# A graph network on one core: attention scores of tiles 0 to 3 moved behind the last attention product, and two chunks of a score row moved and spread together

### What does this kernel compute?

```python
# layer 3, two steps (s = 0, 1)
A = _adj_from_feats(Xa, W1, W2, W3)     # softmax over the kept logits (top p = 0.9)
Xf = R @ Xf
Xa = A @ Xa                             # the attention product
Z = Z + (Xf @ U1s[s] + Xa @ U2s[s])
...
x = x + (layernorm(X + Z) * gamma + beta)
# layer 4, eight heads
Wh = jnp.einsum('nf,hfd->hnd', x, W)    # x is relu(layernorm(x)) here
e_src = jnp.einsum('hnd,hd->hn', Wh, a1)
e_dst = jnp.einsum('hnd,hd->hn', Wh, a2)
e = leaky_relu(e_src[:, :, None] + e_dst[:, None, :], 0.2)
e = jnp.where(adj[None] > 0, e, NEG)
att = softmax(e, axis=-1)
h = elu(jnp.einsum('hnm,hmd->hnd', att, Wh))
...                                     # and an MLP of four products
```

### What was edited?

The scores of tiles 0 to 3, with their transposes (turn_h4) and the transposed scores (turn_ed), move from inside attention(1, 9) and attention(1, 10) to behind the last attention product, ahead of and between those of tiles 4 to 7. ScalarE's copies follow in its own order. The first two chunks of the row, columns 0 to 1023, are copied by one keep_ed(0, CUT) instead of two, behind the scores of tile 7, and spread_ed(0) stands next to spread_ed(1). The counts of the semaphores ed_turned and ed_row follow. What is computed stays the same.

```diff
--- before.py
+++ after.py
@@ -280,7 +280,6 @@
     G2_KEPT = [22, 27, 32, 37, 42, 47, 52, 57, 63, 68, 73]
     TURN_LATER = (1,)
     WA_KEPT = 81
-    LATE_TURNS = range(0, 4)
     P_ADDED = ([9, 10, 11, 12, 13, 14, 14, 15, 15.25, 16, 16], [8, 10, 11, 13, 14, 16, 16.5, 17.5, 19, 20.5, 21.5])
     PAIR = 2
     TRIALS = ROUNDS * PAIR
@@ -371,7 +370,7 @@
                 e.dma_start(PT[t % 2], ins["adjT_rows"][t * P:(t + 1) * P, :]).then_inc(S[f"row{t % 2}_in"], 16)
             load_mask_t(0)
             load_mask_t(1)
-            e.wait_ge(S["ed_row"], 3)
+            e.wait_ge(S["ed_row"], 2)
             e.dma_start(rows_dram[0:8, :], QKT[0:8, :]).then_inc(S["rows_out"], 16)
             e.wait_ge(S["rows_out"], 16)
             e.dma_start(DB[1], rows_dram[1:2, 0:N].to_broadcast([P, N])).then_inc(S["db1_in"], 16)
@@ -803,7 +802,7 @@
                 e.activation(both[:, first:last, :].rearrange("p t j -> p (t j)"), score_cols(first, last), ACT.Copy).then_inc(S["scores_kept"], 1)
 
             def keep_ed(first, last):
-                e.wait_ge(S["ed_turned"], 1 + (first > 0) + (first >= CUT))
+                e.wait_ge(S["ed_turned"], 1 + (first >= CUT))
                 e.activation(QKT[0:8, first:last], ps[0:8, 1536 + first:1536 + last], ACT.Copy).then_inc(S["ed_row"], 1)
 
             def keep_wh(t):
@@ -822,27 +821,26 @@
             masks(7, NT)
             turned(1, 9)
             h4(0, 0, 4)
-            for t in LATE_TURNS:
-                keep_h4(t)
-            keep_scores(0, 4)
             turned(1, 10)
             root_of(3, 4)
             root_of(2, 7)
             h4(1, 4, 7)
-            keep_ed(0, 512)
             root_of(2, 7)
             root_of(1, 9)
             h4(2, 7, 9)
+            for t in range(0, 4):
+                keep_h4(t)
+            root_of(1, 9)
+            keep_scores(0, 4)
             keep_h4(4)
             keep_h4(5)
-            keep_h4(6)
-            root_of(1, 9)
-            keep_h4(7)
             root_of(1, 10)
             h4(3, 9, 10)
+            keep_h4(6)
+            keep_h4(7)
             keep_scores(4, 8)
             keep_h4(8)
-            keep_ed(512, CUT)
+            keep_ed(0, CUT)
             root_of(1, 10)
             keep_h4(9)
             keep_scores(8, 10)
@@ -1697,7 +1695,7 @@
 
             def spread_ed(c):
                 a, z = CHUNKS[c]
-                e.wait_ge(S["ed_row"], c + 1)
+                e.wait_ge(S["ed_row"], 1 + (c > 1))
                 e.matmul(ps[:, 1536 + a:1536 + z], ones[0:1, :], QKT[0:1, a:z], start=True, stop=True).then_inc(S["ed_wide"], 1)
 
             def turn_qk():
@@ -1730,20 +1728,8 @@
                 for k in range(NT):
                     if s == 0 and t and k == 3:
                         turn_xa(t - 1)
-                    if s and k == 6 and t == NT - 2:
-                        score_tiles(LATE_TURNS)
-                    if s and k == 6 and t == NT - 2:
-                        e.wait_ge(S["h4_copied"], len(LATE_TURNS))
-                        e.wait_ge(S["scores_kept"], 1)
                     if k == 6 and t < NT - 1 and t not in TURN_LATER:
                         turn_pt(n + 1, 1 - b)
-                    if s and t == NT - 1 and k == 4:
-                        e.wait_ge(S["keep_ready"], 2 * NT)
-                        for i in LATE_TURNS:
-                            last = turn_ed(i)
-                        last.then_inc(S["ed_turned"], 1)
-                    if s and t == NT - 1 and k == 10:
-                        spread_ed(0)
                     if s == 0 and t and k == 9:
                         project_qk(t - 1)
                     last = e.matmul(bank(6 + b), STk[b][:, k, :], (F[1], F[3])[s][:, k, :], start=(k == 0), stop=(k == NT - 1))
@@ -1815,12 +1801,24 @@
             turn_pt(NT, 0)
             for t in range(NT):
                 attention(1, t)
-            score_tiles(range(4, 8))
+            score_tiles(range(0, 4))
+            turn_h4(4)
+            turn_h4(5)
+            e.wait_ge(S["keep_ready"], 2 * NT)
+            for t in range(0, 4):
+                turn_ed(t)
+            score(4)
+            score(5)
+            turn_h4(6)
+            turn_h4(7)
+            score(6)
+            score(7)
             turn_h4(8)
             for t in range(4, 8):
                 last = turn_ed(t)
             last.then_inc(S["ed_turned"], 1)
             turn_h4(9)
+            spread_ed(0)
             spread_ed(1)
             score(8)
             score(9)
```

### Where does the old version spend its time?

The page is one execution under the profiler, slowest core; times in us unless marked ns, Lnnn a source line. Parts: engine busy times, 40 slices in busy tenths (PEclk is TensorE's granted clock), DMA queues, the critical chain, the costliest instruction groups (busy, mean ns, idle before and its releaser), DMA issues.

```text
span 1654.4 us, 13542 instructions
## 1 busy us (share of the span) xinstructions
PE 1383.2 (84%) x3987; PEld 670.2 (41%) x4001; DVE 1440.2 (87%) x2124; ACT 1110.1 (67%) x1753; POOL 647.9 (39%) x485
## 2 busy tenths in 40 slices
PE   6999999986999970577799999979899205999998
PEld 3444444542444430254344444444364102444443
DVE  6754666579989999997999999999989999999974
ACT  3301214448999999983799999999836204877762
POOL 0000001204646666520356665545000006999950
PEclk9999999998999985698999999979998656999999
DMA  7702232010012100000201111030405110112201
GB/s 289 274 0 70 103 123 81 25 70 1 0 35 70 52 1 0 1 0 1 72 15 35 36 37 51 17 146 1 157 36 173 69 69 35 68 51 85 59 31 67
DMA packets 30031, 103.69 MB, mean 63 GB/s; under 512 B 4960, under 2 KB 5856, under 8 KB 29832
## 3 DMA queue, kind: packets, MB, share of 16 engines
q1 hardware_dynamic: 29960, 102.86, 17.7%
HBM read 96.99 MB, written 5.86 MB: 62 GB/s over the span
## 4 chain that ended last, share of the span: by engine, by line
PE 44%; DVE 26%; issue 12%; POOL 11%; ACT 6%; DMA 0%; SPq 0%; ACTq 0%; DVEq 0%; POOLq 0%
PE ps L1484 16%; POOL arena L494 10%; DVE arena L1364 8%; DVE arena L1166 5%; PE ps L1510 5%; PE ps L1557 4%; PE ps L1749 4%; DVE ps L1166 3%; PE ps L1579 3%; PE ps L1808 2%; PE ps L1527 2%; DVE ps L1279 2%; PE ps L1893 1%; PE ps L1856 1%; PE ps L1866 1%
## 5 line engine op out<-in xcount | busy, mean ns | idle before, releaser
L1484 PE MATMUL ps<-arena 128*128 128x512 f32 x858 | 377.3, 596 | 13.0 <-ACT arena L683 11.7
L1166 DVE SCALAR_TENSOR_TENSOR arena<-arena 128x1354 bf16<-128x1354 f32 x182 | 294.8, 1622 | 0.6
L479 POOL TENSOR_SCALAR arena<-arena 128x1 f32<-128x1 f32 x192 | 175.4, 914 | 274.5 <-ACT arena L605 273.5
L605 ACT ACTIVATE arena<-arena 128x1354 bf16<-128x1354 f32 x192 | 273.5, 1424 | 9.8 <-POOL arena L473 3.8
L613 ACT ACTIVATE arena<-arena 128x1354 bf16<-128x1354 f32 x192 | 270.8, 1411 | 0.0
L1166 DVE SCALAR_TENSOR_TENSOR ps<-arena 128x1354 f32<-128x1354 f32 x154 | 251.1, 1631 | 0.5
L1484 PEld LDWEIGHTS ps<-arena 128*128 128x128 f32 x858 | 163.3, 191 | 215.1 <-issue 198.7
L494 POOL TENSOR_TENSOR arena<-arena 128x1354 f32<-128x1354 f32 x64 | 214.1, 3384 | 87.6 <-DVE arena L1447 87.6
L480 POOL TENSOR_SCALAR arena<-arena 128x1 f32<-128x1 f32 x192 | 230.2, 1199 | 18.6
L1856 PE MATMUL ps<-arena 128*128 128x512 f32 x528 | 206.6, 550 | 13.7 <-ACT arena L882 8.6
L1579 PE MATMUL ps<-arena 128*128 128x512 f32 (+2 forms) x568 | 189.2, 485 | 16.1 <-ACT arena L691 12.8
(11 more groups left out here) (201 smaller groups left out, 1830.6 us busy)
## 6 DMA issues: line engine op xcount, KB each, us to landing
arena<-adjT_blocks SPq DMA_DIRECT2D x44, 704.0 KB, 4.0
arena<-score_rows SPq DMA_DIRECT2D x23, 677.0 KB, 4.1
arena<-adj_rows SPq DMA_DIRECT2D x22, 704.0 KB, 4.2
arena<-adjT_rows SPq DMA_DIRECT2D x22, 704.0 KB, 5.3
arena<-L_gnn_U SPq DMA_DIRECT2D x4, 1024.0 KB, 9.0
x_spill<-arena SPq DMA_DIRECT2D x1, 2816.0 KB, 9.1
arena<-x_spill SPq DMA_DIRECT2D x1, 2816.0 KB, 11.0
arena<-x SPq DMA_DIRECT2D x1, 2048.0 KB, 11.1
```

Source lines behind the costliest of these rows:

```text
L479: step(e.tensor_scalar(ge[:, c], signs[:, c], float(N), mid[:, c], ALU.add, ALU.mult))
L605: e.activation(ACT_SCRATCH[0], E[:, t, :], ACT.Sign, bias=mid[:, t:t + 1], accum_out=signs[:, t:t + 1]).then_inc(S["act_sum"], 1)
L1166: e.scalar_tensor_tensor(out=scratch, in0=E[:, t, :], scalar=mid[:, t:t + 1], in1=E[:, t, :], op0=ALU.is_gt, op1=ALU.mult, accum_out=Fm[:, ...
L1484: last = e.matmul(acc, lhs[:, k, :], rhs[:, k, :], start=(k == 0), stop=(k == NT - 1 and not last_open))
```

### How fast was the old version?

| | |
|---|---|
| median of 3 runs | 1656.69 us (1655.34 to 1660.0) |
| the profiled execution | 1656.31 us, span 1654.4 us |
| granted TensorE clock, mean of the span | 0.921 |
| PE / DVE / ACT / POOL busy | 84% / 87% / 67% / 39% |
| chain that ended last | PE 44%, DVE 26%, issue 12%, POOL 11%, ACT 6% |

### What happened to the run time?

Change in run time: +0.61%.

The changed kernel takes 1667.2 us (median of 4 runs, 1666.6 to 1668.35) against 1656.86 us before: 10.3 us more, a ratio of 1.0061 with a 95% interval of 1.0049 to 1.0074. The profiled execution took 1667.33 us with a span of 1665.5 us, 11.1 us longer than the span before.

The account below looks back on a forecast made before the run. TensorE was taken to set the end around the change. The product 3 us earlier, then 5.9 and 19.8 us behind it, put spread_ed(1) 11.8 us later; 10 us was taken, giving 1667.0 us, range 1661.0 to 1670.5.

Parts of the forecast that it names:

- three terms of the sum: Last product 3 us earlier; behind it, 5.9 us for tiles 0 to 3 and 19.8 us for the remaining small work.
- deduction: Tail behind the last product: 10 us taken instead of 11.8, as some stretches may still be granted the full clock.
- The seam: Where spread_ed(1) ends and VectorE's first maximum starts, at 1242.3 us: a shift there should reach the end one for one.
- This term: Up to the last attention product's end: without the removed pieces it should end 3 us earlier, near 1228.4 instead of 1231.4.
- The 5.9: Directly behind the last product: tiles 0 to 3 take about 5.9 us, to 1234.3.
- The 19.8: Tail at the lower clock: scoring tiles 4 to 7, turning tiles 8 and 9, transposed scores, two spreads, wider copy: 19.8 us.
- The way to the other side: Tail stays at the upper clock: 19.8 becomes about 10, spread ends near 1244.5, 1659 us; chance of same 0.11.

### Why was the prediction right?

The prediction gave 1667.0 us, slower, and the kernel took 1667.2 us against 1656.86 before. The main cause is the place of the scores of tiles 0 to 3: with them alone moved behind the last attention product the kernel took 1667.48 us, with only the two chunks of the row joined 1658.61 us, and with two of the four tiles put back in front 1661.99 us. The path and the waits came as predicted. The size is in part luck: three terms of the sum were off, two of them the other way from the third, and a deduction took up most of the rest.

- The seam passes on one for one, as predicted. VectorE's first maximum starts when the spread of the row ends, and it moved by 11.08 us between the two profiles, the end of the span by 11.1. Of this, 1.34 us stood in that pair of executions before the change acts; 9.74 us are the change's.
- In front of the last transpose of a selected tile there was little to win, as predicted. The scores filled 6.31 us on TensorE, but the transpose behind them also needs the last selected tile from VectorE. Without the scores TensorE waits 4.61 us for it, and with two tiles put back it waits 1.73 us, while the transpose starts only 0.2 us later. The time from the start of the removed scores to the end of the last product shrank by 2.5 us, from 24.46 to 22.0, where the prediction gave 3. This term was too large by 0.5, as the sum left out the clock. It was at the lower level from about 1210.6 to 1217.4 us, longer than before, and the transposes and the product took 17.24 us; before they took 16.66 without the removed pieces. Part of this is chance: in the kernel with added dense products, which does the same work up to that point, the clock fell at about 1216.0 us and they took 16.83.
- Behind the product the moved work came back whole, and dearer, as predicted. From the end of the product to the first maximum it was 10.8 us before and is 23.0 now, 12.2 more. Less the 2.5 won in front, that is the 9.7.
- The clock has its own share. With dense products put between the small ones the granted clock stayed at 1.00, and the rest of the tail took 16.4 us. So the lower clock costs 6.6 of the 23.0. Before, the tail ran at the lower level from about 1236.6 to 1242.3 us, and the pieces of the chain in it took some 2.6 us more than like pieces at 1.00 (a spread 2.02 against 1.05, a turn, the four transposes of a tile, 0.93 against 0.48). Of the 12.2 us, then, about 4 are clock and about 8 are moved work at the upper clock, an estimate.
- The tail was priced too high. By the terms of the prediction it was 25.7 us (5.9 for tiles 0 to 3 and 19.8 for the rest), and measured are 23.0. The 5.9 were too small: tiles 0 to 3 took 6.9, since the clock fell inside their last scores, at 1234.5 us. The 19.8 were too large by 3.7. The two spreads were put at 4.1 us at the lower clock and took 2.1, because the clock came back 0.3 us after they began, at about 1251.6 us. And a turn was put at 1.06 and a score at 1.8 us by the length of their rows, while two turns in a row advance the chain by 1.79 us and two scores by 3.2 to 3.4, since the rows of pipelined matmuls overlap; this makes most of the remaining 1.7.
- The deduction was near by luck. The sum gave a delay of 11.8 us, and the prediction took 10, as some stretches might still be granted the full clock; no row gave the 1.8. The spreads did get it in the changed kernel. With the scores alone moved they took 2.07 us each at 0.50, and the kernel took 1667.48 us all the same.
- The way to the other side, that the clock stays up through the tail without added work, did not come: the clock fell about 4 us behind the product.

The chain of waits of the changed kernel, from the end of the product to the first maximum, shows the overlap taken out (start us, us, what; L1577 is a score, L1582 a turn, L1694 a transposed score, L806 the copy of the row, L1699 a spread):

```profile
1234.35 2.97 PE ps L1577 x16
1237.32 1.79 PE ps L1582 x8
1239.10 0.85 PE ps L1694 x4
1239.95 3.23 PE ps L1577 x16
1243.18 1.79 PE ps L1582 x8
1244.97 3.43 PE ps L1577 x16
1248.39 0.93 PE ps L1582 x4
1249.33 0.87 PE ps L1694 x4
...
1250.22 1.02 ACT arena L806
1251.24 0.04 issue
1251.29 2.12 PE ps L1699 x4
```

The Trainium skill, page "TensorE: Matmul & The Clock Gate", section "What's actually happening", says of the array's clock that "the default state is throttled, and activity releases the throttle". This case agrees in part: the same small work ran at 1.00 with dense products between it, but without them TensorE was busy by its rows from 1235 to 1251 us and stayed at 0.50, and there the measurement decides.

### What carries over to other kernels?

Before work is taken from in front of an operation, look for what else that operation waits for: work that fills such a wait is free there, and costs its full time on the chain where it is put instead. Price small matmuls behind a dense product at the clock that the rows show for such a stretch (here four transposes of a tile 0.93 us at 0.50 against 0.48 at 1.00), and add up distances from start to start, not the lengths of overlapping rows. Padding with dense work to hold the clock up can cost as much as it returns: here it cost 7.2 us and returned 6.6.

### What did the hardware show that was not expected?

TensorE was busy for 16.00 of 16.00 us, from 1235 to 1251 us of the changed kernel, and was granted 0.50 of its clock all that time. It did narrow matmuls and transposes only; what it had done before the clock fell was the same for about 4 us, with one wait of 0.25 us in it, and the dense product before that. In the kernel with dense products added between this small work it was idle for more time, 0.75 us of the 20 from 1232 to 1252 us, and kept 1.00. The Trainium skill, page "TensorE: Matmul & The Clock Gate", section "Why this matters for your kernels", ties a drop in the middle of a kernel to idle gaps between bursts of matmuls. Here there was no gap in the stretch and only that short wait before the fall, and the measurement decides: an engine that is busy by its rows can lose its clock too.

How far behind the end of the product the clock fell was not steady: about 5.1 us in the kernel before, 4.1 in the changed one, 4.4 with only the chunks joined and 7.6 with two tiles put back in front, by the granted clock of the stretch in which it fell. Ten runs with the joined chunks alone spread from 1654.7 to 1662.63 us. Their time goes with the mean granted clock: the four runs above 1660 us had 0.916 or 0.917, the six below 1659 us 0.919 to 0.923. That the moments at which the clock falls and rises make this spread fits these numbers, but was not tested.
